# A two-layer graph kernel: column sums in 32-column quarters, and row degrees brought to columns by small transfers

**Trace summary.** The page is one execution under the profiler, slowest core; times in us unless marked ns, Lnnn a source line. Parts: engine busy times, 40 slices in busy tenths (PEclk is TensorE's granted clock), DMA queues, the critical chain, the costliest instruction groups (busy, mean ns, idle before and its releaser), DMA issues.

```text
span 1142.8 us, 18069 instructions
## 1 busy us (share of the span) xinstructions
PE 1106.4 (97%) x7057; PEld 462.2 (40%) x7057; DVE 985.8 (86%) x582; ACT 903.6 (79%) x1196; POOL 69.1 (6%) x96
## 2 busy tenths in 40 slices
PE   6899999999999999999999999999999999999997
PEld 2333433343334333443344344434443444444443
DVE  6899799989998998799888987898789878788785
ACT  3888688878887888788887887787878787797761
POOL 4000000100010001000100000000000000120000
PEclk9999999999999999999999999999999999999999
DMA  9899899989997999789968986797769772988871
GB/s 370 298 400 424 356 343 399 392 340 372 398 386 269 368 391 351 278 322 395 378 243 314 410 319 241 287 400 281 259 245 381 289 253 92 398 288 302 296 264 60
DMA packets 48675, 367.25 MB, mean 321 GB/s; under 512 B 7344, under 2 KB 8464, under 8 KB 32208
## 3 DMA queue, kind: packets, MB, share of 16 engines
q10 hardware_dynamic: 30096, 307.77, 70.1%
q1 hardware_dynamic: 14288, 47.98, 11.5%
q0 software_dynamic: 4208, 10.36, 2.5%
HBM read 317.82 MB, written 47.19 MB: 319 GB/s over the span
## 4 chain that ended last, share of the span: by engine, by line
PE 66%; DVE 20%; ACT 5%; DMA 5%; issue 3%; ACTq 1%; DVEq 0%
PE l L483 23%; DVE deg_acc L1037 11%; PE rank L467 10%; PE tot L452 6%; PE part L510 6%; PE rank L668 6%; DVE mask L1023 5%; PE part L668 5%; DMA codes<-code 4%; PE part L467 2%; ACT code L761 2%; PE e L531 2%; PE e L556 1%; ACT w_direct L756 1%; PE e L525 1%
## 5 line engine op out<-in xcount | busy, mean ns | idle before, releaser
L483 PE MATMUL l<-adj,h_all 128*64 128x512 f32 x2048 | 527.8, 596 | 11.5 <-DVE h_all L982 10.2
L1037 DVE TENSOR_TENSOR deg_acc<-deg_acc,adj 128x4096 f32<-128x4096 f32 x117 | 517.0, 4418 | 0.0
L1023 DVE TENSOR_SCALAR mask<-adj 128x3072 bf16<-128x3072 f32 x128 | 224.9, 1757 | 90.5 <-PE rank L467 71.0
L756 ACT ACTIVATE w_direct<-rank 128x512 int16<-128x512 f32 x288 | 168.3, 600 | 69.9 <-PE rank L467 65.7
L467 PE MATMUL rank<-mask,here 128*64 128x512 bf16 x928 | 179.1, 386 | 8.9 <-ACT w_direct L756 4.9
L761 ACT ACTIVATE code<-part 128x1024 uint8<-128x1024 f32 x152 | 155.2, 1021 | 36.9 <-PE part L467 35.4
L483 PEld LDWEIGHTS l<-adj,h_all 128*64 128x64 f32 x2048 | 144.5, 138 | 83.8 <-issue 21.1
L713 ACT ACTIVATE mask<-adj 128x512 bf16<-128x512 f32 (+1 forms) x181 | 145.6, 805 | 2.2 <-DMA adj<-adj_t 2.2
L467 PE MATMUL part<-mask,here 128*64 128x512 bf16 x608 | 118.2, 386 | 1.0 <-ACT code L761 0.7
L467 PEld LDWEIGHTS rank<-mask,here 128*64 128x64 bf16 x928 | 51.9, 109 | 156.0 <-ACT code L761 52.8
L510 PE MATMUL part<-w_direct,support 128*64 128x512 bf16 x768 | 114.9, 379 | 0.0
(11 more groups left out here) (169 smaller groups left out, 836.4 us busy)
## 6 DMA issues: line engine op xcount, KB each, us to landing
adj<-adj_t ACTq DMA_DIRECT2D x126, 2048.0 KB, 10.4
codes<-code ACTq DMA_DIRECT2D x80, 512.0 KB, 11.7
adj<-codes SPq DMA_DIRECT2D x45, 512.0 KB, 5.2
mask<-codes SPq DMA_DIRECT2D x17, 512.0 KB, 5.5
code<-codes SPq DMA_DIRECT2D x9, 512.0 KB, 5.4
deg_acc<-codes SPq DMA_DIRECT2D x9, 512.0 KB, 4.5
adj<-adj_t SPq DMA_DIRECT2D x2, 2048.0 KB, 11.3
mask<-before SPq DMA_DIRECT2D x256, 4.0 KB
```

Source lines behind the costliest of these rows:

```text
L483: ins = nc.tensor.matmul(l0_ps[halves[c], :], h_all[:, place(tau), :], adj[:, n % SLOTS, cols], start=tau == 0, stop=True, skip_group_chec ...
L756: nc.scalar.activation(w_direct[:, k % 2, cols].bitcast(I16), rank_ps[:, cols], ACT.Relu, bias=bias, scale=CODE_UNIT).then_inc(relu_done, 1)
L1023: nc.vector.tensor_scalar(mask[:, n % RING, OWN_TILE + 1:, :].rearrange("p k i -> p (k i)"), adj[:, n % SLOTS, (OWN_TILE + 1) * STRIP:], 0 ...
L1037: nc.vector.tensor_tensor(deg_acc[:], deg_acc[:], adj[:, n % SLOTS, :], ALU.add).then_inc(deg_added, 1)
```

**Timings so far.**

| | before |
|---|---|
| median of 3 runs | 1146.81 us |
| the profiled execution | 1144.9 us, span 1142.8 us |
| PE (TensorE) busy | 1106.4 us, 97% |
| DVE (VectorE) busy | 985.8 us, 86% |
| ACT (ScalarE) busy | 903.6 us, 79% |
| POOL (GpSimd) busy | 69.1 us, 6% |
| chain that ended last | PE 66%, DVE 20%, ACT 5%, DMA 5% |
| eviction `before<-tot`, 128x512 | 128 times, 692 ns each |
| transfer `adj_v<-rows_t` on the GpSimd queue | 8 times, 256 KB, 5.5 us from issue to landing |
| transfers `mask<-before` on the SyncE queue | 256 times |

**Reference program.**

```python
# layer 0
h = maximum(layernorm(x), 0)
deg = sum(adj, axis=1, keepdims=True)
neigh = adj @ h / (deg + 1.0)
x = x + concatenate([h, neigh], axis=-1) @ W.T
# layer 1
h = maximum(layernorm(x), 0)
support = h @ weight
mask = (adj != 0)
rank = cumsum(mask, axis=1)
deg = rank[:, -1:]
k = minimum(deg, 100.0)
pos = rank - (deg - k)
w = mask * where(pos > 0, 0.5 ** (k - pos), 0.0)
x = x + w @ support + bias
```

**Patch.**

- The column sums split the 1024 nodes of a strip into four quarters, one for each 32 columns of the array, and the 64 tiles of a strip into two segments of 32. A group's totals are 16 products of 128x256 where there were 8 of 128x512. In the middle of a strip four products with `not_first` and four with `carry` start the second segment.
- Totals are issued after tile 1 of a group, not after tile 2, in stored groups from the fourth group on that do not open a strip. The eviction is 128x256, and the rows travel in four transfers per group where there were two.
- For strips 0 to 6 the degrees are two products with ones as weights, accumulated onto the sums that the opening left in the same bank for strip 0, evicted by ScalarE to `feat_t`, and carried to `st[:, 9]` by 8 GpSimd transfers of 128 elements. Strip 7 keeps the narrow products. VectorE takes the degrees in the second group of the next strip.
- Steps of the end of a strip come a group later; `DIRECT_GROUPS[3]` goes from 6 to 4. The first rows are done in two halves, and the products with them are split to match.

```diff
-DIRECT_GROUPS = (0, 2, 4, 6, 6, 8, 10, 12)
+DIRECT_GROUPS = (0, 2, 4, 4, 6, 8, 10, 12)
...
+    def totals_at(n):
+
+        if n < 3:
+            return 3 if n < 2 else 2
+        return 2 if is_direct(n) or n % groups == 0 else 1
...
+        quads = [slice(q * SEG, (q + 1) * SEG) for q in range(4)]
+        nodes = [slice(q * QUAD, (q + 1) * QUAD) for q in range(4)]
+        segments = GROUP * groups // SEG
+        seg_groups = SEG // GROUP
...
+        def counted(n):
+
+            seg = n % groups // seg_groups
+            return slice(seg * QUAD, (seg + 1) * QUAD)
...
-                for c in range(2):
-                    row = F * c + n % groups * GROUP
-                    sp.dma_start(mask[0:1, n % RING, :, chunks[c]], before[row:row + GROUP, n % RING, :]
+                first = n % seg_groups * GROUP
+                for q in range(4):
+                    row = SEG * q + first
+                    sp.dma_start(mask[0:1, n % RING, :, nodes[q]], before[row:row + GROUP, n % RING, :]
                                  ).then_inc(before_in[n % RING], 16)
...
+            def degree_columns(e):
+
+                pool.wait_ge(deg_copied, e + 1)
+                for t in range(TILES):
+                    half, part = divmod(t, TILES // 2)
+                    row = feat_t[F * half:F * half + 1, part * P:(part + 1) * P]
+                    pool.dma_start(st[:, 9, place(t):place(t) + 1], row.rearrange("o (p x) -> o p x", x=1)).then_inc(deg_in, 16)
...
+            pool.dma_start(adj_v[:], rows_t[0]).then_inc(adj_v_in, 16)
...
                 if s:
-                    pool.wait_ge(rank_v_ready, s)
-                pool.dma_start(adj_v[:], rows_t[s]).then_inc(adj_v_in, 16)
+                    pool.wait_ge(rank_v_ready, 2 * s)
+                    pool.dma_start(adj_v[:], rows_t[s]).then_inc(adj_v_in, 16)
+                if s:
+                    degree_columns(s - 1)
...
+                if n % groups == seg_groups:
+
+                    for q in range(4):
+                        nc.tensor.matmul(tot_ps[quads[q], counted(n)], carry[:, q, :], before[:, (n - 1) % RING, :],
+                                         start=False, stop=True, skip_group_check=True)
                 for k in range(GROUP):
-                    tau = n % groups * GROUP + k
+                    tau = n % seg_groups * GROUP + k
                     matrix = later_z if k == OWN_TILE else later
-                    for c in range(2):
-                        ins = nc.tensor.matmul(tot_ps[halves[c], :], matrix[:, tiles - 1 - tau:2 * tiles - 1 - tau],
-                                               mask[:, n % RING, k, chunks[c]], start=tau == 0, stop=True,
+                    for q in range(4):
+                        ins = nc.tensor.matmul(tot_ps[quads[q], counted(n)], matrix[:, SEG - 1 - tau:2 * SEG - 1 - tau],
+                                               mask[:, n % RING, k, nodes[q]], start=n % groups == 0 and k == 0, stop=True,
                                                skip_group_check=True)
+                if n % groups == seg_groups - 1:
+                    for q in range(4):
+                        ins = nc.tensor.matmul(tot_ps[quads[q], counted(n + 1)], not_first[:],
+                                               mask[:, n % RING, GROUP - 1, nodes[q]], start=True, stop=True, skip_group_check=True)
...
-                else:
-                    pe.wait_ge(pe_sums_ready, 1)
-                for t in range(TILES):
-                    col = deg_ps[:, place(t):place(t) + 1]
-                    ins = nc.tensor.matmul(col, deg_part[:, t * P:(t + 1) * P], ones[:, 0:1],
-                                           start=True, stop=True, skip_group_check=True)
-                    if e == 0:
-                        ins = nc.tensor.matmul(col, pe_sums[:, in_half(t)], half_ones[:, t // 4:t // 4 + 1],
-                                               start=False, stop=True, skip_group_check=True)
+                if e == strips - 1:
+
+                    for t in range(TILES):
+                        ins = nc.tensor.matmul(deg_ps[:, place(t):place(t) + 1], deg_part[:, t * P:(t + 1) * P], ones[:, 0:1],
+                                               start=True, stop=True, skip_group_check=True)
+                    ins.then_inc(deg_done, 1)
+                    return
+                for c in range(2):
+                    ins = nc.tensor.matmul(e1_ps[halves[c], :], ones[:], deg_part[:, chunks[c]], start=e > 0, stop=True,
+                                           skip_group_check=True)
                 ins.then_inc(deg_done, 1)
...
-            end_at = {(0, 0): [end_agg], (7, 1): [end_h1t], (7, 3): [end_support], (8, 2): [end_own]}
+            end_at = {(0, 0): [end_agg], (8, 1): [end_h1t], (8, 3): [end_support], (9, 2): [end_own]}
...
-                nc.scalar.activation(before[:, n % RING, :], tot_ps[:], ACT.Identity, bias=before_bias[:, 0:1]
+                nc.scalar.activation(before[:, n % RING, :], tot_ps[:, counted(n)], ACT.Identity, bias=before_bias[:, 0:1]
...
+            def degree_copy(e):
+                act.wait_ge(deg_done, e + 1)
+                nc.scalar.activation(feat_t[:], e1_ps[:], ACT.Copy).then_inc(deg_copied, 1)
...
             def degree(e):
-                dve.wait_ge(deg_done, e + 1)
-                step(nc.vector.tensor_scalar(st[:, 9, 0:TILES], deg_ps[:, 0:TILES], 1.0, None, ALU.add))
-                settled()
-                nc.vector.reciprocal(st[:, 10, 0:TILES], st[:, 9, 0:TILES]).then_inc(r_ready, 1)
+                if e == strips - 1:
+                    dve.wait_ge(deg_done, strips)
+                else:
+                    dve.wait_ge(deg_in, 128 * (e + 1))
+                sums = deg_ps if e == strips - 1 else st[:, 9, 0:TILES]
+                step(nc.vector.tensor_scalar(st[:, 4, 0:TILES], sums, 1.0, None, ALU.add))
+                settled()
+                nc.vector.reciprocal(st[:, 10, 0:TILES], st[:, 4, 0:TILES]).then_inc(r_ready, 1)
...
-            end_at = {0: [x1_scale], 1: [x1_add], 2: [x1_mean], 3: [x1_centre], 4: [x1_squares], 5: [x1_var], 6: [h1_part], 8: [residue]}
+            end_at = {1: [degree, x1_scale], 2: [x1_add], 3: [x1_mean], 4: [x1_centre], 5: [x1_squares], 6: [x1_var], 7: [h1_part],
+                      9: [residue]}
```

More of the change, by code:

```diff
@@ L35 @@
 STRIP = 2 * CHUNK
+QUAD = STRIP // 4
+SEG = 32
 TILES = STRIP // P
@@ L141, in build_program @@
         support = sb("support", [P, tiles, 2 * F], F16)
-        before = sb("before", [P, RING, CHUNK], BF16)
+        before = sb("before", [P, RING, QUAD], BF16)
         adj_v = sb("adj_v", [P, CHUNK], F32)
@@ L145, in build_program @@
         w_v = sb("w_v", [P, strips, CHUNK], I16)
-        support_v = sb("support_v", [P, 2, 2 * F], F16)
+        support_v = sb("support_v", [P, 2, 2, 2 * F], F16)
         neigh_t = sb("neigh_t", [P, CHUNK], F32)
@@ L157, in build_program @@
         ones = sb("ones", [P, F], F32)
-        half_ones = sb("half_ones", [P, 2], F32)
         here = sb("here", [P, P], BF16)
-        later = sb("later", [P, 2 * tiles - 1], BF16)
+        later = sb("later", [P, 2 * SEG - 1], BF16)
         here_z = sb("here_z", [P, P], BF16)
-        later_z = sb("later_z", [P, 2 * tiles - 1], BF16)
+        later_z = sb("later_z", [P, 2 * SEG - 1], BF16)
+        not_first = sb("not_first", [P, SEG], BF16)
+        carry = sb("carry", [P, 4, SEG], BF16)
         below = sb("below", [P, 1], BF16)
@@ L212, in build_program @@
         pe_sums_done = sem("pe_sums_done")
-        pe_sums_ready = sem("pe_sums_ready")
+        deg_copied = sem("deg_copied")
+        deg_in = sem("deg_in")
         mask_ready = sem("mask_ready")
@@ L368, in first_supports @@
                     rows = support[0:1, own(e), :].rearrange("p (t half) f -> p half t f", half=2)[:, half]
-                    for c in range(2):
-                        pool.dma_start(support_v[F * c + row:F * c + row + TILES // 2, c, :], rows).then_inc(support_v_in, 16)
+                    for q in range(4):
+                        at = SEG * q + row % SEG
+                        pool.dma_start(support_v[at:at + TILES // 2, row // SEG, q % 2, :], rows).then_inc(support_v_in, 16)
+            def degree_columns(e):
[4 more added lines that the diff above has]
+                    pool.dma_start(st[:, 9, place(t):place(t) + 1], row.rearrange("o (p x) -> o p x", x=1)).then_inc(deg_in, 16)
             def diagonal(t, value, base):
@@ L387, in _ @@
             for half, value, base in ((0, 0.0, -OWN_TILE - 1), (1, 1.0, -OWN_TILE)):
-                rows = steps_z[:, half, :].rearrange("p (c q) -> p c q", c=2)
+                rows = steps_z[:, half, :].rearrange("p (c q) -> p c q", c=4)
                 compare = ALU.is_ge if half == 0 else ALU.not_equal
                 link(nc.gpsimd.affine_select(out=rows, in_=rows, compare_op=compare, fill=value, base=base,
```

(91 more changed lines are left out.)

9 lines of the change are left out of this document (2 added, 7 removed).

**Estimate beforehand.** TensorE was taken to bound direct groups, with VectorE and transfers nearly as full in stored ones. Quarters 11 + 7, eviction and sooner totals 3, degrees 7, minus 10 for waits, gave 18 us saved: 1129 us, range 1102 to 1154.

**After the run.** Run time went up by 3.6%.

The changed kernel takes 1186.95 us (median of three runs, 1186.08 to 1189.28): 1.0358 times the time before, 95% interval 1.0324 to 1.0392. It is slower by some 40 us.

A forecast was written before the change was run, and what follows sets the result against it.

The forecast's parts named there:

- the 3 us that were counted for them and the shorter eviction: Stored groups: shorter ScalarE eviction and totals issued a tile sooner help a little, 3 us.
- Quarters: Column sums: sixteen 256-column products, four side by side, take 0.55 to 0.65 us for 0.86; 11 us in 46 direct groups.
- the 82 stored groups return a third of it: Column sums in stored groups: TensorE time saved returns only in part, counted at a third, 7 us.
- Degrees: Per strip, two full-width f32 products, 0.86 us, replace sixteen narrow ones, 1.95 us, seven times: 7 us saved.
- The 10 us set against them: Seven strip starts: VectorE waits some 7 us for degrees; 1.5 us of each reaches the end, 10 us lost.
- the 16 us: Path of the degrees: eight GpSimd transfers in a row, each holding its queue 2.03 us, take 16 us.
- Two more stored groups: Two groups moved from direct to stored: about neutral, later decoding and product cost what their direct products did.
- The strongest way to the other side: Weight loads pace quarters, no gain; VectorE's 7 us wait passes on seven times, less 7 us: about 1187 us at worst.

**Why the prediction was wrong.**

Forecast were 1129 us and a faster kernel; measured were 1186.95 us, 40 us slower than before. The step that failed was to count the totals issued a tile sooner as a small help, in the 3 us that were counted for them and the shorter eviction. They are the main cause of the loss: TensorE stood idle 63.3 us ahead of them.

- **The place of the totals: the main cause.** The totals of group n+2 need the mask of its first tile, which ScalarE makes behind the rank eviction of tile 0 of group n. After tile 1 of the group that mask is not there: it ended at 541.41 us and the totals began at 541.50, with TensorE idle for 0.97 us, in 65 stored groups, 63 us in sum. With the totals back at their old place the changed kernel took 1160.6 us, 26 us less; with only their place moved the kernel before took 1211.2 us, 66.7 us more than its own 1144.5 us in runs beside it; with ScalarE's tile put last among the products of the totals, at the sooner place, the changed kernel took 1163.1 us and its wait was 0.48 us, 31.9 us in sum. The prediction looked at what an earlier issue lets follow, and not at what the issued work itself waits for. The trace of the kernel before already had the answer. There, in strip 4, TensorE is done with tile 1 at 522.84 us, ScalarE's mask (L713) ends at 523.74, and the totals (L452) start at 524.16, so the mask was ready by 0.4 us at the old place and late by 0.9 us at the new one:

```profile
522.69 1.05 ACT L713 ACTIVATE mask<-adj 128x1024 bf16<-128x1024 f32 x1
...
522.84 0.41 PE L467 MATMUL rank<-mask,here 128*64 128x512 bf16 x2
...
524.16 0.38 PE L452 MATMUL tot<-mask,later_z 128*64 128x512 bf16 x2
```

- **The row transfers: a cost of their own, not priced at all.** Quarters need four transfers per group for two. Four in the kernel before, for the same bytes, made it 1174.4 us, 29 us slower, with TensorE waiting 31.3 us for a group's rows of counts in partition 0. In the changed kernel this wait is 10.7 us, with the totals at the old place 40.9 us: the sooner totals bring the rows sooner, so the two costs do not add. No run took the additional transfers out of the changed kernel, so their share of its 40 us is not known. The page DMA: Bandwidth & Descriptors of the Trainium skill, under Rules for kernel authors, advises to coalesce many small transfers into one. The run with four agrees.
- **Quarters: mechanism right, size a little off.** Expected were 0.25 us saved per group, 11 us in direct groups. A direct group went from 7.75 to 7.56 us, 0.19 us, about 9 us. The Trainium skill, page TensorE: Matmul & The Clock Gate, Why this matters for your kernels, gives 2.38 times for three 32-column products of 512 side by side. Here sixteen products of 256 in four column groups of the array took 0.55 us where eight of 512 in two took 0.86, 1.56 times. That the 82 stored groups return a third of it is not seen: with the totals at the old place, VectorE was busy 58.6 of 60 us there at a DMA share of 1.00, and the rest went into the wait for rows.
- **Degrees: wrong in the size, on the cautious side.** Two products of 512 columns held TensorE for 0.86 us where the narrow ones took 1.95, as counted (the prediction says sixteen narrow products; the program has eight in a strip, and the trace lists each f32 product twice). The 10 us set against them, for VectorE waiting on eight transfers in a row, did not come: they are issued in 5.5 us, not 16, and without them the changed kernel took 1189.6 us, no less. The 2.03 us for each, from which the 16 us were counted, came from a transfer of 256 KB, and these have 512 bytes.
- **Two more stored groups: right.** Alone they gave 1145.8 us, a ratio of 0.9994.
- **The second phase: 11 us longer, not priced.** It went from 166.6 to 177.8 us, and stayed at 178.3 us with the totals at their old place, where it is most of the 16 us that this kernel is still slower than the one before. The two more stored groups alone make 3.5 us of it and win as much in the strips. TensorE waits 4.9 us for the last supports, which now travel in eight transfers for four; this was only read from the traces and no run changed it. What remains, 2.8 us, fits an estimate read in the same way. The products of the first rows, cut into smaller ones, hold TensorE 0.54 us for 0.43, eight times: 0.9 us. And in two short stretches the granted clock was between its two levels (1.2 and 2.4 GHz), 0.83 from 1000 to 1010 us and, behind the wait of 4.9 us, 0.89 from 1045 to 1060 us, where the kernel before had 1.00 in each stretch from 970 to 1060 us: some 1.5 us each.
- **The strongest way to the other side** named 1187 us for quarters that gain nothing and a 7 us wait of VectorE at seven strip starts. The measured time is close to it by luck, since neither happened. Its own terms also give another sum: seven times 7 us less the 7 us of the degrees are 42 us, so 1189 us, and 1164 us with half of the waits hidden, where it says 1160.
- **What stays open.** How the 28 us by which the seven strips are longer (832.5 to 860.8 us) divide between the idle time ahead of the totals, the rows, and what the quarters give back; and the cause of the second phase's wait for supports, which no run changed.

**What to carry to other kernels.**

Before work is issued sooner, list each semaphore it waits for and look up when its last releaser ends in a group of the timeline: a producer on another engine does not move with it, and an in-order engine turns the difference into idle time for all that stands behind, here 0.97 us in each of 65 groups. When a tile is cut finer, count the transfers that follow from the new layout as well as the products; and if the pieces of a job depend on different producers, put the late one last with its own wait. When undoing one part leaves a loss, cut the time into phases before naming its cause: here most of the 16 us left lay in a phase that the undone part never touched.

**What was not expected of the hardware.**

- With the bytes unchanged, splitting small transfers on one queue cost much: four of 2 KB per group for two of 4 KB made the kernel 29 us slower over 128 groups, with 0.572 us of issue for each.
- A GpSimd transfer of 128 elements of 4 bytes to 128 partitions took 0.53 us to issue in the median, 0.70 on average, and one of 128 rows of 2 KB 2.03 us; so the partitions alone do not set it. Nor does the shape alone: the first transfer of such rows, at the start of the changed kernel, took 0.59 us.
- The profile named no releaser ("issue") for 65 waits on the masks of two engines, and named ScalarE's mask once TensorE waited for it alone.
